# Starting the first attention quad before the last blocks are projected

### Which function is being tuned?

```python
q = (x @ Wq.T + bq).reshape(b, s, 16, 8) * 8 ** -0.5
k = (x @ Wk.T + bk).reshape(b, s, 16, 8)
v = (x @ Wv.T + bv).reshape(b, s, 16, 8)
probs = softmax(einsum('bqhd,bkhd->bhqk', q, k))
out = einsum('bhqk,bkhd->bqhd', probs, v).reshape(b, s, d) @ Wo.T + bo
x = layernorm(x + out)
```

### Which lines change?

The loop over eight blocks becomes straight code. Blocks 0 to 3 are projected and split as before. The inputs of blocks 4 to 7 are loaded near the beginning, behind the rows of ones, into four stretches of xa (where the probabilities lie later), and the split buffers move from xa to mixed. Quad 0 is loaded after the stores of blocks 0 and 1, quad 1 after those of blocks 2 to 5. Blocks 4 and 5 are projected before the maxima, blocks 6 and 7 between them, all through two banks of PSUM. For these late blocks ScalarE adds the bias of queries and keys and GpSimd does the subtraction of the high part, both VectorE's work before. The waits for all stores and the ones rows move from ScalarE to VectorE.

```diff
@@ constants and memory
+EARLY_BLOCKS = 4
+        x_late = [xa[:, n * BLOCK:(n + 1) * BLOCK] for n in range(BLOCKS - EARLY_BLOCKS)]
-                  for p in range(SPLITS)] for m in (xa, xb)]
-        one_rows = xa[0:MAX_ROWS, SPLITS * SPLIT:SPLITS * SPLIT + SEQ].bitcast(BF16)
+                  for p in range(SPLITS)] for m in (mixed, xb)]
+        one_rows = mixed[0:MAX_ROWS, SPLITS * SPLIT:SPLITS * SPLIT + SEQ].bitcast(BF16)
@@ SyncE
-            X_AHEAD = 4
-            for g in range(X_AHEAD):
-                load_x(g)
-            for g in range(BLOCKS):
-                if g + X_AHEAD < BLOCKS:
-                    load_x(g + X_AHEAD)
+            for g in range(2):
+                load_x(g)
+            sp.wait_ge(const_step, CONSTS)
+            for r in range(RING):
+                for at in (SPLIT_ROWS, TILE_ROWS + SPLIT_ROWS):
+                    sp.dma_start(k_rows[r][at:at + MAX_ROWS, :, :],
+                                 one_rows.rearrange("p (t n) -> p t n", t=2)).then_inc(ones_in, 16)
+            for n, memory in enumerate(x_late):
+                g = EARLY_BLOCKS + n
+                sp.dma_start(memory, xT[:, g * BLOCK:(g + 1) * BLOCK]).then_inc(x_late_in[n], 16)
+            for g in range(2, EARLY_BLOCKS):
+                load_x(g)
+            store_split(0)
+            store_split(1)
+            for p in range(2):
+                sp.wait_ge(split_out[p].sem, split_out[p].done(0))
+            load_quad(0, 0)
+            for g in range(2, 6):
                 store_split(g)
-                if g == BLOCKS - 3:
-                    sp.wait_ge(const_step, CONSTS)
-                    (ones rows, as above)
-                    for p in range(2):
-                        sp.wait_ge(split_out[p].sem, split_out[p].done(0))
-                    load_quad(0, 0)
             load_quad(1, 1)
+            for g in range(6, BLOCKS):
+                store_split(g)
+            load_max(0, 0, 0)
             for stored in split_out:
                 sp.wait_ge(stored.sem, stored.done(BLOCKS // SPLITS - 1))
-            load_max(0, 0, 0)
@@ GpSimd
+            def split_rest(g):
+                for n, (whole, rest) in enumerate(((blk_b, blk_d), (blk_c, blk_e))):
+                    pool.wait_ge(hi_ready[n].sem, hi_ready[n].done(g))
+                    pool.wait_ge(lo_ready[n].sem, lo_ready[n].reuse(g))
+                    pool.sem_inc(waited[1], 1)
+                    nc.gpsimd.tensor_tensor(rest[g % 2][:, :], whole[g % 2][:, :], split[n][g % SPLITS][:, 0, :], ALU.subtract)\
+                        .then_inc(late_rest[n].sem, 1)
+            for g in range(EARLY_BLOCKS):
+                split_low(g)
+            for g in range(EARLY_BLOCKS, BLOCKS + 1):
+                if g < BLOCKS:
+                    split_rest(g)
+                if g > EARLY_BLOCKS:
+                    split_low(g - 1)
             pool.wait_ge(v_ready.sem, v_ready.done(BLOCKS - 1))
+            part_max(0, 0, 0)
             stage_v(0, 0)
             stage_v(1, 1)
-            part_max(0, 0, 0)
@@ TensorE
+            def late_bank(g, part):
+                return banks[6 + (3 * g + part) % 2]
+            def project_late(g):
+                n = g - EARLY_BLOCKS
+                pe.wait_ge(x_late_in[n], 16)
+                if n:
+                    pe.wait_ge(late_ready[1].sem, late_ready[1].done(n - 1))
+                mm(late_bank(g, 0), wq_s[:, :], x_late[n], start=True, stop=True).then_inc(late_made[0].sem, 1)
+                if n:
+                    pe.wait_ge(v_ready.sem, v_ready.done(g - 1))
+                mm(late_bank(g, 1), wk_s[:, :], x_late[n], start=True, stop=True).then_inc(late_made[1].sem, 1)
+            def values_late(g):
+                pe.wait_ge(late_ready[0].sem, late_ready[0].done(g - EARLY_BLOCKS))
+                project_values(g, late_bank(g, 2))
+            for g in range(EARLY_BLOCKS, EARLY_BLOCKS + 2):
+                project_late(g)
+                values_late(g)
             pe.wait_ge(ones_in, 2 * 16 * RING)
             pe.wait_ge(const_step, CONSTS)
+            late_qk, late_v = {3: 6, 7: 7}, {5: 6, 9: 7}
             for g in range(MAX_LEAD):
+                if g in late_qk:
+                    project_late(late_qk[g])
+                if g in late_v:
+                    values_late(late_v[g])
                 if g == MAXES // 2:
+                    pe.wait_ge(late_ready[1].sem, late_ready[1].done(BLOCKS - 1 - EARLY_BLOCKS))
+                    pe.wait_ge(v_ready.sem, v_ready.done(BLOCKS - 1))
                     turn_max(0, 0, 0)
@@ ScalarE
+            def late_high(g):
+                n = g - EARLY_BLOCKS
+                for m, (whole, bias, scale) in enumerate(((blk_b, bq_s, SCALE), (blk_c, bk_c, 1.0))):
+                    act.wait_ge(late_made[m].sem, late_made[m].done(n))
...
+                    nc.scalar.activation(whole[g % 2][:, :], banks[6 + (3 * g + m) % 2], ACT.Identity, scale=scale,
+                                         bias=bias[:, 0:1]).then_inc(late_ready[m].sem, 1)
+                act.wait_ge(split_out[g % SPLITS].sem, split_out[g % SPLITS].reuse(g // SPLITS))
+                for m, whole in enumerate((blk_b, blk_c)):
+                    act.wait_ge(late_ready[m].sem, late_ready[m].done(n))
+                    copy(split[m][g % SPLITS][:, 0, :], whole[g % 2][:, :]).then_inc(hi_ready[m].sem, 1)
+            for g in range(EARLY_BLOCKS, BLOCKS + 1):
+                if g < BLOCKS:
+                    late_high(g)
+                if g > EARLY_BLOCKS:
+                    late_mid(g - 1)
-            for stored in split_out:
-                act.wait_ge(stored.sem, stored.done(BLOCKS // SPLITS - 1))
-            act.wait_ge(ones_in, 2 * 16 * RING)
@@ VectorE
+            late_values(4)
+            late_values(5)
+            late_v = {6: 6, 10: 7}
             for g in range(MAX_LEAD):
+                if g in late_v:
+                    late_values(late_v[g])
                 if g == MAXES // 2:
                     join_max(0, 0, 0, g - 1)
                 read_max(g, g // MAXES, g % MAXES, first_pair(g))
+            dve.wait_ge(ones_in, 2 * 16 * RING)
+            for stored in split_out:
+                dve.wait_ge(stored.sem, stored.done(BLOCKS // SPLITS - 1))
             attend(0, 0, begin=True)
```

More of the change, by code:

```diff
@@ L200, in program @@
         wqkv_s, wout_s = sb("wqkv_s", [P, 3 * D]), sb("wout_s", [P, D])
-        bq_c, bk_c = sb("bq_c", [P, 1]), sb("bk_c", [P, 1])
+        bq_c, bk_c, bq_s = sb("bq_c", [P, 1]), sb("bk_c", [P, 1]), sb("bq_s", [P, 1])
         bv_r, bo_r = sb("bv_r", [P, D]), sb("bo_r", [P, D])
@@ L324, in program @@
         rest_ready = [event(n, "dve") for n in ("q_rest", "k_rest")]
+        late_made = [event(n, "pe") for n in ("late_q_made", "late_k_made")]
+        late_ready = [event(n, "act") for n in ("late_q_ready", "late_k_ready")]
+        late_rest = [event(n, "pool") for n in ("late_q_rest", "late_k_rest")]
+        bias_scaled = sem("bias_scaled")
+        x_late_in = [sem(f"x_late_in{n}") for n in range(BLOCKS - EARLY_BLOCKS)]
         mid_ready = [event(n, "act") for n in ("q_mid", "k_mid")]
@@ L455, in load_x @@
                 sp.dma_start(blk_a[g % 2][:, :], xT[:, g * BLOCK:(g + 1) * BLOCK]).then_inc(x_in[g % 2].sem, 16)
-            X_AHEAD = 4
-            for g in range(X_AHEAD):
+            for g in range(2):
                 load_x(g)
-            for g in range(BLOCKS):
-                if g + X_AHEAD < BLOCKS:
-                    load_x(g + X_AHEAD)
-                store_split(g)
-                if g == BLOCKS - 3:
-                    sp.wait_ge(const_step, CONSTS)
[L466 to L469, removed]
-                    for p in range(2):
-                        sp.wait_ge(split_out[p].sem, split_out[p].done(0))
-                    load_quad(0, 0)
+            sp.wait_ge(const_step, CONSTS)
[14 more added lines that the diff above has]
+            for g in range(2, 6):
+                store_split(g)
             load_quad(1, 1)
+            for g in range(6, BLOCKS):
+                store_split(g)
+            load_max(0, 0, 0)
             for stored in split_out:
                 sp.wait_ge(stored.sem, stored.done(BLOCKS // SPLITS - 1))
-            load_max(0, 0, 0)
             attend(0, 0)
@@ L588, in _, with split_low @@
             assert made[0] == CONSTS
[L591 to L597, removed]
+            def split_low(g):
+                for n, rest in ((0, blk_d), (1, blk_e)):
+                    pool.wait_ge(mid_ready[n].sem, mid_ready[n].done(g))
+                    nc.gpsimd.tensor_tensor(split[n][g % SPLITS][:, 2, :], rest[g % 2][:, :], split[n][g % SPLITS][:, 1, :],
+                                            ALU.subtract).then_inc(lo_ready[n].sem, 1)
+            def split_rest(g):
[7 more added lines that the diff above has]
+                split_low(g)
             def stage_v(i, r):
@@ L743, in _, with project_values @@
```

(61 more changed lines are left out.)

### What does the profiler show before the change?

How to read it: one execution, slowest core, us unless ns; L and a number is a source line. 1 busy time by engine, 2 the same in 40 slices (tenths; PEclk the granted TensorE clock), 3 DMA queues, 4 the chain that set the end, 5 groups by cost and what they waited for, 6 DMA issues and landing times.

```text
span 1484.7 us, 30180 instructions
## 1 busy us (share of the span) xinstructions
PE 1235.5 (83%) x9504; PEld 621.7 (42%) x9505; DVE 1041.0 (70%) x1867; ACT 863.9 (58%) x1427; POOL 377.3 (25%) x425
## 2 busy tenths in 40 slices
PE   6289999999999999999971499289997999899881
PEld 3022222222222222233260388145556433788860
DVE  7599999999999999999352144669996400344438
ACT  5068888888888888888860145422226444344443
POOL 5100000000000000000414444066650276244443
PEclk9579999999999999999995699589998999999996
DMA  5200000000000000014373122500000011122233
GB/s 177 101 23 23 23 19 14 15 23 23 23 23 23 23 18 13 17 29 163 94 127 69 47 60 56 190 1 0 1 0 1 16 49 54 41 59 58 57 92 114
DMA packets 54968, 72.68 MB, mean 49 GB/s; under 512 B 8556, under 2 KB 42604, under 8 KB 54360
## 3 DMA queue, kind: packets, MB, share of 16 engines
q1 hardware_dynamic: 45544, 50.12, 10.6%
q0 software_dynamic: 8464, 20.96, 5.6%
q10 hardware_dynamic: 864, 0.26, 0.1%
HBM read 41.66 MB, written 29.34 MB: 48 GB/s over the span
## 4 chain that ended last, share of the span: by engine, by line
PE 51%; ACT 15%; issue 11%; DVE 7%; DMA 6%; POOL 6%; SPq 1%; ACTq 1%; DVEq 1%; POOLq 0%
PE sums L798 14%; ACT xa L1127 11%; PE pair L768 7%; PE pair L821 7%; DMA routed_outputs<-arena,home 4%; PE pair L951 4%; PE pair L1006 4%; PE pair L1040 3%; PE pair L1032 3%; PE pair L962 3%; POOL arena L713 3%; POOL sorted_rows L681 2%; DVE arena L1311 2%; ACT o_rows L1081 1%; PE turn L782 1%
## 5 line engine op out<-in xcount | busy, mean ns | idle before, releaser
L1311 DVE TENSOR_REDUCE arena<-pair 128x2 f32<-128x1024 f32 x512 | 610.4, 1221 | 47.4 <-PE pair L768 34.3
L1127 ACT ACTIVATE xa<-pair 128x1024 f32<-128x1024 f32 x512 | 519.3, 1021 | 110.4 <-PE pair L821 101.9
L798 PE MATMUL sums<-xa,arena 128*32 128x256 f32 x4096 | 327.7, 392 | 11.8 <-ACT o_rows L1081 9.4
L768 PE MATMUL pair<-arena 48*128 48x512 bf16 x1024 | 203.3, 395 | 45.8 <-DMA arena<-split_parts 19.8
L1198 ACT ACTIVATE arena<-pair,arena 128x128 f32<-128x128 f32 x440 | 125.4, 368 | 186.1 <-PE pair L951 186.1
L821 PE MATMUL pair<-arena 50*128 50x512 bf16 x1024 | 200.5, 388 | 2.2 <-DVE arena L1311 1.7
L951 PE MATMUL pair<-arena 128*128 128x128 f32 x880 | 127.7, 290 | 25.2 <-DVE arena L1509 19.3
L689 POOL DMA_INDIRECT routed_outputs<-arena,home x110 | 105.0, 954 | 171.3 <-DVE arena L1513 168.0
L798 PEld LDWEIGHTS sums<-xa,arena 128*32 128x32 f32 x4096 | 80.9, 108 | 155.3 <-issue 145.5
L611 POOL CAST arena<-arena 128x16 bf16<-128x16 f32 x32 | 6.3, 197 | 510.0 <-DVE arena L1319 510.0
L821 PEld LDWEIGHTS pair<-arena 50*128 50x128 bf16 x1024 | 49.1, 92 | 197.9 <-issue 115.5
(11 more groups left out here) (210 smaller groups left out, 1317.2 us busy)
## 6 DMA issues: line engine op xcount, KB each, us to landing
arena<-sorted_rows SPq DMA_DIRECT2D x112, 64.5 KB
sorted_rows<-xb POOLq DMA_DIRECT2D x4, 1548.0 KB, 16.0
arena<-split_parts SPq DMA_DIRECT2D x64, 96.0 KB
arena<-routed_outputs SPq DMA_DIRECT2D x24, 256.0 KB, 2.9
w_s<-in_w SPq DMA_DIRECT2D x2, 2064.0 KB, 7.9
arena<-split_parts SPq DMA_DIRECT2D x64, 64.0 KB
w_s<-in_w SPq DMA_DIRECT2D x2, 2048.0 KB, 12.5
split_parts<-xa SPq DMA_DIRECT2D x8, 384.0 KB, 3.8
```

The costliest lines, as they stand in the source:

```text
L768: last = mm(pairs[pair][:, u, :], q_rows[r][at, t, m * P:(m + 1) * P], k_rows[r][at, t, half * BLOCK:(half + 1) * BLOCK], start=True, stop ...
L798: last = mm(sums_bank[VPAD * h:VPAD * (h + 1), cols], v_quad[r][:, kt, h, :], probs[:, (2 * a + t) % 4, u, cols], start=kt == 0 and part = ...
L1127: nc.scalar.activation(probs[:, (2 * a + t) % 4, :, :].rearrange("p u n -> p (u n)"), pairs[score_pair(first, 2 * a + t)][:, :, :].rearran ...
L1311: nc.vector.tensor_reduce(half_max[r][:, m, 2 * t:2 * t + 2, half:half + 1], pairs[pair][:, :, :], AX.X, ALU.max, negate=True)\
```

### How fast was the old version?

| | us |
|---|---|
| median of three runs | 1487.05 (1484.96 to 1490.82) |
| profiled execution | 1486.48 |
| its span | 1484.7 |
| TensorE matmul busy | 1235.5 (83%) |
| VectorE busy | 1041.0 (70%) |
| ScalarE busy | 863.9 (58%) |
| GpSimd busy | 377.3 (25%) |

### Faster or slower?

New time over old: 0.9914, so faster.

The changed kernel takes 1474.88 us (median of four runs, 1472.46 to 1477.31) against 1487.44 us for the kernel before (four runs, 1484.96 to 1490.82). By the medians that is 12.6 us faster. The ratio is 0.9914, with a 95% interval of 0.9888 to 0.994.

The account below looks back on a forecast made before the run. The prediction took one chain up to the first attention scores to bound the kernel: quad 0 loaded 14 us earlier, less 4 us for additions and stalls, saves 10 us. It forecast 1476.5 us, range 1469 to 1484.

Parts of the forecast that it names:

- One chain bounds the opening, and what it loses the end gains: Up to the first attention scores: projections, quad 0's fetch, 24 maxima, then attention; shortening this opening shortens the end by as much.
- The maxima begin 14 us earlier: Opening: quad 0's loads begin near 27 us, take 13.85 us as before, so maxima begin near 41 us, 14 us earlier.
- 4.0 us to landing: Loading queue: block 1's last store, issued at 22.64 us before, lands about 4.0 us later, letting quad 0's loads begin.
- One reading: Opening of the kernel before: every projection and split was said to run before quad 0 is fetched.
- 4 us are lost again between the maxima: Stretch of maxima: value additions and TensorE stalls take back 4 of the 14 us.
- Two value additions: VectorE, between the maxima: two additions of 0.68 us each, estimated at 1.4 us together.
- waits for TensorE: Between the maxima: projections of blocks 6 and 7 interrupt TensorE beyond the three buffered pairs, costing 2 to 3 us.
- The slow rate that the forecast took: TensorE's projections: 2.07 us per pair of matmul pieces, so a block's query, key and values need some 5 us.
- GpSimd's extra subtractions end in time: GpSimd, between the maxima: its extra subtractions should end before the sixteenth maximum needs it.
- The coupling of TensorE to the slower engines: Loop of maxima: TensorE waits on ScalarE, VectorE, GpSimd; 14 us and more lost, about 1495 us; chance of slower 0.05.
- The early inputs were treated as free, on a queue nearly idle: Loading queue, beginning: ones rows and late inputs are issued before the first store is ready, when the queue was nearly idle.
- The sum: Opening: 14 us earlier maxima less 4 us lost gives 10 us; scoring starts near 74 us.

### Why was the prediction right, and where its sum was off?

The main cause of the measured 12.6 us is that quad 0 is fetched as soon as the two blocks it needs are stored. Its first load moved from 40.94 to 25.38 us, the first scores of the second pass from 84.06 to 71.97 us. Putting that load alone behind the stores of three more blocks moved the scores back to 88.49 us and the time to 1493.04 us.

- **One chain bounds the opening, and what it loses the end gains: held, to within some 3 us.** With quad 0 loaded late, scores started 16.5 us later and the time rose by 18.2 us; with only the late inputs moved, 8.9 and 9.55 us. In the changed kernel scores were 12.1 us earlier and the median 12.6 us shorter. That these two are so close is partly luck: the execution whose trace gives the 12.1 us, the longest of the four, gained only 9.1 us in its span. It lost 3.1 us late in attention, where the forecast expected nothing to change.
- **The maxima begin 14 us earlier: the mechanism held, the size was short.** It was 15.5 us. The load itself takes as long as before (13.87 us against 13.85). The term that was mis-sized is the store ahead of it: the forecast took 4.0 us to landing, the median of eight stores; block 1's last store landed in 2.61 us (4.8 before). Why it was faster was not tried. One reading was also inexact: not every projection and split ran before quad 0 was fetched. Its load stood behind block 5's store and the ones rows, whose issue alone took 3.8 us (they now go out near the beginning), while GpSimd split the last two blocks until 43.9 us.
- **4 us are lost again between the maxima: held, at 3.4.** Two value additions cost 0.6 us each on the chain (1.4 us were forecast for both), and waits for TensorE 2.0 us (2 to 3 forecast). That most of these waits come from TensorE's own time was shown by a run with a quarter of the columns in blocks 6 and 7: the first 16 maxima took 19.8 us instead of 21.6, at a granted clock of 0.50 to 0.54. The slow rate that the forecast took, 2.07 us for a pair of pieces, was also what block 6 got, since the granted clock was 0.50 from 39.40 to 45 us, after 2.74 us of idling. Block 7, at the higher clock, was cheaper (1.13 us). The Trainium skill, TensorE: Matmul & The Clock Gate, Part 1, says that the throttled state is the default and that activity releases it. The trace agrees, with 0.50 after the idle time and 1.00 from 50 to 55 us. With the inputs of blocks 4 to 7 loaded behind quad 0, TensorE had no pause before the maxima: at a granted clock of 1.00 from 50 to 60 us the same work took 19.9 us.
- **GpSimd's extra subtractions end in time: held.** Its last split ended at 58.57 us, VectorE's sixteenth reduction at 61.64. The coupling of TensorE to the slower engines, by which the time could have come out longer, reached the chain once: TensorE waited 0.91 us for a value addition of VectorE before block 7's keys, and the two together left VectorE 0.42 us without work.
- **The early inputs were treated as free, on a queue nearly idle: held for quad 0, but the forecast gave them too little weight.** They delay block 2's projection, which began at 18.75 us (15.48 before, and 15.87 with these inputs moved behind quad 0's loads); nothing on the chain waits for it. The change needs them early: with them issued behind quad 0's loads the kernel took 1484.43 us, since TensorE's program has blocks 4 and 5 before the maxima and waited for their inputs until 42.14 us.

The sum came to 10 us; 12.1 us were measured at the first scores. From the median of 1487.05 us it gives 1477.05 us; the 1476.5 us that were forecast are half a microsecond below it, without a reason given. 1474.88 us were measured.

### What carries over to other kernels?

When a pipeline's first consumer needs only part of what a prologue makes, ask which of the prologue's results it waits for, and start it there; what it was worth here is the distance on the loading queue (15.5 us), less what the rest of the prologue costs when it is pushed in between (3.4 us). Inputs of the work that is put off have to be under way before the consumer's loads take the queue: with them issued behind those loads here, three quarters of the gain were gone. Look at the clock when work is pushed into another engine's loop: block 6's projections ran at a granted clock of 0.50 here, and the 16 maxima took 21.6 us, against 19.9 us in the run that had 1.00.

### What was not expected of the hardware?

In the profiled executions of the changed kernel, of the one with quad 0 loaded late and of the one with the inputs of blocks 4 to 7 loaded behind quad 0, TensorE waited 1.73, 1.74 and 2.01 us without a releaser near the place where the loop over quads ends. Between the copies out of the attention sums, which come twice a quad, the two stretches around that place took 23.1 and 21.0 us in the changed kernel, against 20.7 and 20.3 before. Together that is 3.1 us more than in the kernel before, and 2.3 us in each of the other two. The kernel before and the run with a quarter of the columns show no such wait. The straight code at the beginning cannot be the whole reason, as the run with a quarter of the columns has it too; what brings the wait was not tried and stays open.
